# Recurrence and ternary MLP of a small language model: turns started one earlier, split and reordered, second bias added to the residual rows

### What does this kernel compute?

```python
def rmsnorm(x):
    var = jnp.mean(jnp.square(x), axis=-1, keepdims=True)
    return x * jax.lax.rsqrt(var + 1e-06)

def activation_quant(x):
    scale = 127.0 / jnp.clip(jnp.max(jnp.abs(x), axis=-1, keepdims=True), EPS, None)
    return jnp.clip(jnp.round(x * scale), -128, 127) / scale

def bitlinear(x, w, b):          # values: activation_quant(rmsnorm(x)) @ weight_quant(w).T + b
    ...

h = h + recurrence(layernorm(h))             # out = scan of k * v; layernorm; @ Wo
n = layernorm(h)
h = h + bitlinear(gelu(bitlinear(n, w1, b1)), w2, b2)   # 256 -> 1024 -> 256
```

### What was edited?

The ternary MLP's turns begin at b = SEAM = 13, one turn of the recurrence sooner. PE's turn comes in two parts: first down(u - 1) and the first half (t = 0) of up(u + 2), then h_transposes(u), the second half of up(u + 2) and x_transposes(u + 3); in the seam the recurrence's turn stands between the two. ScalarE's turn of the recurrence comes in two parts, lead and trail, with the ternary turn between them from b = 15 on. ScalarE does scaled_rows after squares, no longer before. POOL adds b2 to the rows of H ahead of time (biased_rows of tile u + 2, once h_integers of tile u + 1 is done), and VectorE's finish multiplies down's result, adds these rows and writes the output tile; the tile fin and POOL's addition behind finish are gone.

```diff
--- before.py
+++ after.py
@@ -2132,16 +2132,18 @@
                                          scale=-1.0)
             m.then_inc(xc_ready, 1)
 
-        def turn(b):
+        def lead(b):
             staged(key_evac, b + 1)
             staged(summed, b - 2)
             staged(affine, b - 1)
             staged(centred, b - 3)
             staged(shifted, b + 3)
+
+        def trail(b):
             staged(out_normalise, b)
             staged(normalise, b + 4)
 
-        return turn
+        return lead, trail
 
     def vector(dve):
 
@@ -2255,7 +2257,6 @@
     hf = sb("hf", [P, NT, F], F32)
     hi = sb("hi", [P, NT, F], BF16)
     hT = sb("hT", [P, NT, FJ, P], BF16)
-    fin = sb("fin", [P, NT, D], F32)
     res = sb("res", [P, 2, NT, D], F32)
     psX, psT = banks["X"].rearrange("p k t -> p (k t)"), banks["T"]
     psH = banks["early"][:, :, :].rearrange("p (t c) f -> p t (c f)", t=NT)
@@ -2268,7 +2269,7 @@
     h_ready, ss2_ready, am2_ready, rs2_ready, seam2 = (s_(n) for n in ("h_ready", "ss2_ready", "am2_ready", "rs2_ready", "seam2"))
     c2_chain, fac2_ready, deq2_ready, h_used = (s_(n) for n in ("c2_chain", "fac2_ready", "deq2_ready", "h_used"))
     hi_ready, ht_done, ht_ready, d_done = (s_(n) for n in ("hi_ready", "ht_done", "ht_ready", "d_done"))
-    fin_ready, sum_ready = (s_(n) for n in ("fin_ready", "sum_ready"))
+    hb_ready, sum_ready = (s_(n) for n in ("hb_ready", "sum_ready"))
     stored = [s_(f"stored{i}") for i in range(2)]
 
     def staged(stage, n):
@@ -2308,11 +2309,14 @@
         pool.memset(split[:, :, :], 0.0).then_inc(consts, 1)
         pool.wait_ge(consts, 1)
 
-        def finish(u):
-            pool.wait_ge(fin_ready, u + 1)
-            need(pool, stored[u % 2], 16 * (u // 2))
-            pool.tensor_tensor(res[:, u % 2, :, :], H[:, u * NT:(u + 1) * NT, :], fin[:, :, :], ALU.add
-                               ).then_inc(sum_ready, 1)
+        def biased_rows(u):
+
+            pool.wait_ge(xi_ready, u + 1)
+            need(pool, hi_ready, u)
+            h = H[:, u * NT:(u + 1) * NT, :]
+            d = b2[:, :]
+            pool.tensor_tensor(h, h, bass.AP(tensor=d.tensor, offset=d.offset, ap=[d.ap[0], [0, NT], d.ap[1]]), ALU.add
+                               ).then_inc(hb_ready, 1)
 
         def h_root(u):
             pool.wait_ge(ss2_ready, u + 1)
@@ -2339,7 +2343,7 @@
                 split_scales(pool, 1)
             staged(h_root, u + 1)
             staged(h_scales, u + 1)
-            staged(finish, u - 1)
+            staged(biased_rows, u + 2)
 
         return turn
 
@@ -2355,21 +2359,20 @@
             pe.transpose(psX[:, KB * T:KB * T + P], split[:, u * NT:(u + 1) * NT, :].rearrange("p t s -> p (t s)"), identb[:, :]
                          ).then_inc(xt_done, 1)
 
-        def up(u):
+        def up(u, t):
             pe.wait_ge(xt_ready, u + 1)
             if u == 0:
-                for read in ("xs_ready", "key_ready", "kv_ready", "o_ready"):
+                for read in (("xs_ready", "key_ready") if t == 0 else ("kv_ready", "o_ready")):
                     pe.wait_ge(rec[read], B)
-            for t in range(NT):
-                need(pe, h_ready, (u - 1) * NT + t + 1)
-                rows = slice(t * (P // NT), (t + 1) * (P // NT))
-                for c in range(F // 512):
-                    out = psH[:, t, c * 512:(c + 1) * 512]
-                    for kb in range(KB):
-                        pe.matmul(out, xT[:, kb * T + t * P:kb * T + (t + 1) * P], w1[:, kb, c * 512:(c + 1) * 512],
-                                  start=(kb == 0), stop=False)
-                    m = pe.matmul(out, xT[rows, KB * T:KB * T + P], b1[rows, c * 512:(c + 1) * 512], start=False, stop=True)
-                m.then_inc(up_done, 1)
+            need(pe, h_ready, (u - 1) * NT + t + 1)
+            rows = slice(t * (P // NT), (t + 1) * (P // NT))
+            for c in range(F // 512):
+                out = psH[:, t, c * 512:(c + 1) * 512]
+                for kb in range(KB):
+                    pe.matmul(out, xT[:, kb * T + t * P:kb * T + (t + 1) * P], w1[:, kb, c * 512:(c + 1) * 512],
+                              start=(kb == 0), stop=False)
+                m = pe.matmul(out, xT[rows, KB * T:KB * T + P], b1[rows, c * 512:(c + 1) * 512], start=False, stop=True)
+            m.then_inc(up_done, 1)
 
         def h_transposes(u):
             pe.wait_ge(hi_ready, u + 1)
@@ -2384,7 +2387,7 @@
 
         def down(u):
             pe.wait_ge(ht_ready, u + 1)
-            need(pe, fin_ready, u)
+            need(pe, sum_ready, u)
             if u == 0:
                 pe.wait_ge(rec["res"], B)
             for t in range(NT):
@@ -2394,17 +2397,23 @@
 
         def turn(u):
             staged(down, u - 1)
-            staged(up, u + 2)
+            staged(lambda n: up(n, 0), u + 2)
+
+        def rest(u):
+            if u < 0:
+                staged(x_transposes, u + 3)
             staged(h_transposes, u)
-            staged(x_transposes, u + 3)
-
-        return turn
+            staged(lambda n: up(n, 1), u + 2)
+            if u >= 0:
+                staged(x_transposes, u + 3)
+
+        return turn, rest
 
     def scalar(act):
 
         def xt_evac(u):
             act.wait_ge(xt_done, u + 1)
-            need(act, up_done, u)
+            need(act, up_done, u * NT)
             nc.scalar.activation(xT[:, :], psX[:, 0:KB * T + P], ACT.Copy).then_inc(xt_ready, 1)
 
         def scaled_rows(u):
@@ -2435,11 +2444,14 @@
             nc.scalar.activation(hT[:, :, :, :], psT[:, :, :, :], ACT.Copy).then_inc(ht_ready, 1)
 
         def turn(u):
+            if u < 0:
+                staged(scaled_rows, u + 3)
             staged(ht_evac, u - 1)
             staged(xt_evac, u + 2)
             staged(gelu, u + 1)
-            staged(scaled_rows, u + 3)
             staged(squares, u + 1)
+            if u >= 0:
+                staged(scaled_rows, u + 3)
 
         return turn
 
@@ -2490,17 +2502,21 @@
         def finish(u):
             dve.wait_ge(d_done, u + 1)
             dve.wait_ge(deq2_ready, u + 1)
-            need(dve, sum_ready, u)
+            dve.wait_ge(hb_ready, u + 1)
+            need(dve, stored[u % 2], 16 * (u // 2))
             for t in range(NT):
                 c = u * NT + t
-                m = dve.scalar_tensor_tensor(fin[:, t, :], psY[:, t, :], deq2[:, c:c + 1], b2[:, :],
+                m = dve.scalar_tensor_tensor(res[:, u % 2, t, :], psY[:, t, :], deq2[:, c:c + 1], H[:, c, :],
                                              ALU.mult, ALU.add)
-            m.then_inc(fin_ready, 1)
+            m.then_inc(sum_ready, 1)
 
         def turn(u):
+            if u < 0:
+                staged(quantise, u + 3)
             staged(h_integers, u)
             staged(h_limits, u + 1)
-            staged(quantise, u + 3)
+            if u >= 0:
+                staged(quantise, u + 3)
             staged(finish, u - 1)
 
         return x_scales, turn
@@ -2526,7 +2542,8 @@
         qnt = quantised_mlp(nc, sem, ctx, H, k, banks)
         rec = recurrence(nc, sem, ctx, H, k, banks, qnt)
         ter = ternary_mlp(nc, sem, ctx, H, out, k, banks, qnt, rec)
-        BEHIND, SEAM = 4, B - 2
+        BEHIND, SEAM = 4, B - 3
+        FIRST, LAST = -3, B + BEHIND - 1 - SEAM - 3
 
         def turns(recur, think, at_seam=None, at_end=None):
 
@@ -2537,8 +2554,8 @@
                 if at_end is not None and b == B + BEHIND - 1:
                     at_end()
                 if b >= SEAM:
-                    think(b - SEAM - 3)
-            for u in range(B + BEHIND - SEAM - 3, B + 1):
+                    think(b - SEAM + FIRST)
+            for u in range(LAST + 1, B + 1):
                 think(u)
 
         with nc.Block() as block:
@@ -2557,17 +2574,40 @@
             def _(pe):
                 first_half, second_half = qnt["tensor"](pe)
                 recur, think = rec["tensor"](pe), ter["tensor"](pe)
+                think, rest = think
                 first_half()
                 second_half(recur)
-                turns(recur, think)
+                for b in range(B + BEHIND):
+                    recur(b)
+                    if b > SEAM:
+                        rest(b - SEAM + FIRST - 1)
+                    if b >= SEAM:
+                        think(b - SEAM + FIRST)
+                rest(LAST)
+                for u in range(LAST + 1, B + 1):
+                    think(u)
+                    rest(u)
 
             @block.scalar
             def _(act):
                 first_half, second_half = qnt["scalar"](act)
                 first_half()
-                recur, think = rec["scalar"](act), ter["scalar"](act)
+                (lead, trail), think = rec["scalar"](act), ter["scalar"](act)
+
+                def recur(b):
+                    lead(b)
+                    trail(b)
+
                 second_half(recur)
-                turns(recur, think)
+                for b in range(B + BEHIND):
+                    lead(b)
```

(7 more changed lines are left out.)

### Where does the old version spend its time?

One profiled execution on the slowest core, in us unless ns is written; L12 is line 12 of the kernel. 1 busy time (PEld: TensorE's weight loads), 2 busy tenths in 40 slices (PEclk: granted clock), 3 DMA queues, 4 the chain that ended last, 5 costly groups with the idle time before them and its releaser, 6 DMA issues. The chain is left out here.

```text
span 1953.0 us, 37041 instructions
## 1 busy us (share of the span) xinstructions
PE 1781.2 (91%) x11650; PEld 1320.6 (68%) x11650; DVE 1323.5 (68%) x4486; ACT 1208.6 (62%) x3351; POOL 510.9 (26%) x827
## 2 busy tenths in 40 slices
PE   5999999999999999959999799999997667998786
PEld 4788888888888888836666467767775235886343
DVE  5666666666666666633413378888886899997896
ACT  3565555665555655522222179899897777885886
POOL 6222221222221122130000133333332003342554
PEclk9999999999999999979999999999999888999898
DMA  8200000000000000042000000000000000000001
GB/s 204 32 1 2 0 1 0 1 0 1 0 1 0 0 1 0 1 149 80 0 1 1 1 2 1 0 0 0 0 0 1 1 1 1 1 1 1 17 34 38
DMA packets 17212, 27.94 MB, mean 14 GB/s; under 512 B 3024, under 2 KB 13904, under 8 KB 16720
## 3 DMA queue, kind: packets, MB, share of 16 engines
q1 hardware_dynamic: 15568, 22.53, 3.3%
q0 software_dynamic: 1536, 4.20, 1.8%
HBM read 22.52 MB, written 4.19 MB: 14 GB/s over the span
## 5 line engine op out<-in xcount | busy, mean ns | idle before, releaser
L505 ACT ACTIVATE t_pr<-t_sm,t_nmx 128x256 f32<-128x256 f32 x512 | 253.2, 497 | 89.1 <-DVE t_nmx L366 89.1
L366 DVE CUSTOM_DVE_ANT_0 t_sm<-t_ring,t_mask 128x256 f32<-128x256 f32 x512 | 181.5, 420 | 149.8 <-issue 99.7
L258 PE MATMUL t_ring<-t_xT,t_wqk 128*128 128x256 f32 x1024 | 234.2, 382 | 0.7 <-ACT t_xT L522 0.7
L514 ACT ACTIVATE t_at<-t_ring,t_bv 128x256 f32<-128x256 f32 x128 | 53.6, 470 | 255.2 <-PE t_ring L303 255.2
L258 PEld LDWEIGHTS t_ring<-t_xT,t_wqk 128*128 128x128 f32 x1024 | 191.6, 192 | 24.8 <-ACT t_xT L522 1.1
L902 ACT ACTIVATE m_hid<-m_psH,m_bias 128x512 f32<-128x512 f32 x64 | 44.0, 687 | 176.5 <-PE m_psH L824 176.5
L383 DVE TENSOR_SCALAR t_pr<-t_pr,t_rsu 128x256 f32<-128x256 f32 x512 | 146.7, 351 | 4.5
L1600 ACT ACTIVATE r_pr<-r_sm,r_nmx 128x256 f32<-128x256 f32 x256 | 130.3, 509 | 14.4 <-DVE r_nmx L1474 14.4
L824 PE MATMUL m_psH<-m_xT,m_w 128*128 128x512 f32 x256 | 123.5, 606 | 8.3 <-ACT m_xT L894 8.3
L528 ACT ACTIVATE t_pT<-t_ring 128x512 f32<-128x512 f32 x256 | 129.1, 581 | 0.0
L278 PE MATMUL t_ring<-t_qk 64*128 64x256 f32 x1024 | 128.1, 389 | 0.8 <-DVE t_qk L375 0.8
(11 more groups left out here) (313 smaller groups left out, 4002.6 us busy)
## 6 DMA issues: line engine op xcount, KB each, us to landing
out_dram<-b_res SPq DMA_DIRECT2D x16, 256.0 KB, 2.1
m_w<-in_mlp_W_dram SPq DMA_DIRECT2D x2, 1024.0 KB, 6.3
m_braw<-in_ter_w_dram SPq DMA_DIRECT2D x2, 1024.0 KB, 14.1
t_tokb<-in_tok_x_dram SPq DMA_DIRECT2D x1, 1920.0 KB, 12.6
t_wqk<-in_tok_Wq_dram SPq DMA_DIRECT2D x4, 256.0 KB, 4.4
t_wqk<-in_tok_Wk_dram SPq DMA_DIRECT2D x4, 256.0 KB, 5.0
t_wv<-in_tok_Wv_dram SPq DMA_DIRECT2D x4, 256.0 KB, 5.3
t_wo<-in_tok_Wo_dram SPq DMA_DIRECT2D x1, 1024.0 KB, 8.1
```

The costliest lines, as they stand in the source:

```text
L258: m = pe.matmul(out[:, j * T:(j + 1) * T], wqk[:, u, j, k, i * P:(i + 1) * P], xT[:, k, :], start=(k == 0), stop=(k == KB - 1))
L366: m = dve.tensor_tensor_reduce(sm[:, i, j, :], ps_in[:, t * T:(t + 1) * T], mask[:, par, t, :], -1.0, UNSET, ALU.add, ALU.min, nmx[:, i, j ...
L505: m = nc.scalar.activation(pr[:, par, i, j, :], sm[:, i, j, :], ACT.Exp, bias=nmx[:, i, j:j + 1], scale=-1.0, accum_out=su[:, i, j:j + 1])
```

### How fast was the old version?

| | us |
|---|---|
| median of 3 runs | 1956.03 |
| the profiled execution, its own time | 1954.92 |
| its span | 1953.0 |
| PE busy in the span | 1781.2 |
| DVE busy | 1323.5 |
| ACT busy | 1208.6 |
| POOL busy | 510.9 |
| 1880 to 1900 us: busy PE / DVE / ACT / POOL, of 20 | 16.57 / 18.30 / 17.66 / 10.45 |
| 1790 to 1800 us: busy PE / DVE / ACT / POOL, of 10 | 7.42 / 6.53 / 3.69 / 2.61 |
| 1800 to 1810 us: busy PE / DVE / ACT / POOL, of 10 | 8.46 / 3.72 / 8.13 / 1.48 |
| 1810 to 1820 us: granted PE clock, share of 2.4 GHz | 0.66 |

### What happened to the run time?

New time over old: 0.9954, so close to no change.

The changed kernel takes 1947.32 us (median of 5 runs, 1943.81 to 1948.33), the kernel before beside it 1955.89 us (5 runs, 1954.91 to 1957.26). The ratio is 0.9954 with a 95% interval of 0.9939 to 0.9968: faster by 8.6 us, where 19.9 were forecast, and 2.3 us above the forecast range.

What follows compares the result with a forecast made beforehand. A ring through VectorE, PE and ScalarE was taken to set the 8.21 us period, with ScalarE's work and PE's order binding afterwards. Gains of 10.5 + 8 + 1.4 = 19.9 us gave 1936 us, range 1928 to 1945.

Steps and rivals of the forecast that it cites:

- Steady turns: Tiles 0 to 15: multiplication freed of POOL's addition, PE's wait filled; 8.21 to 7.5 us per tile, 10.5 us won.
- Seam: Between recurrence and ternary tiles: earlier first up and gelu bring the first gelu about 9 us forward; 8 us counted.
- End: After the last tile: POOL's last addition, 1.26 us, and its handoff are gone; 1.4 us won.
- The strongest way to the other side: Recurrence's last outputs wait about 4 us in each of four turns, scales 1.3 us per tile; about 1965 us.

### Why was the prediction wrong?

**Steady turns, forecast 8.21 to 7.5 us per tile and 10.5 us in all: near in size, right in its reason for the late tiles, and in part by luck.** The mean over the 15 tiles is 7.58 us, and the gain 9.4 us. The forecast said that POOL's addition beside VectorE's multiplication cost 1.04 us and that ScalarE's own 7.25 us per tile would then bind; the multiplication fell from 2.49 to 1.45 us, the late period is 7.17 us, and ScalarE is busy 19.94 of 20 us there. What the forecast did not see is that neither part wins alone. With the second bias moved alone the period stayed at exactly 8.21 us and the kernel took 1953.42 us against 1956.12; with the new orders alone the period was 7.90 us and the kernel took 1954.75 us. Two rings of nearly equal length had to be shortened together: that of PE and ScalarE (hidden transposes, their copy, down, up), and that of VectorE and POOL (multiply, round, maximum, scales), 8.21 and 7.90 us long in these two runs. From tile 0 to tile 15 the bias alone won 1.0 us, the orders alone 2.9, both 9.4.

**The mean hides that next to nothing was won early.** That it came near 7.5 us is the luck: tiles 0 to 5 took 43.1 us after and 43.5 before, and nearly the whole steady gain, 9.0 us, is in tiles 5 to 15, whose period went below the 7.5. The forecast's 8.21 us is a mean of unequal tiles too: the first two took 9.03 and 9.86 us before, eleven took 8.21, and the last two 6.24 and 7.65. With the ring of VectorE and POOL now short, POOL's one-off splitting of the scales lies on it and makes one tile 9.60 us long; the tile behind it took 9.50 us, as PE's granted clock fell to 0.50 while PE had just waited 2.23 us.

**Seam, forecast 8 us won: wrong, and this is the step that failed.** It said that with the first up begun a turn sooner and gelu ahead of the recurrence's trailing stages the first gelu would come 9 us earlier, and that the rest would follow it. Counted from a common point of the two traces the first gelu came 2.9 us earlier, the second 5.4 us later, and the first hidden transposes 1.6 us later. Idle time of VectorE and ScalarE was taken for room to be filled, but it was time spent waiting on a chain, and the chain got longer: the last recurrence output came 3.5 us later, behind a rounding that waited 2.68 us for PE, and the second half of tile 1's up came behind a recurrence turn of PE that waited for ScalarE and ran at half clock.

The runs show it. With the ternary turns begun one turn later again the kernel took 1943.04 us; with PE's turn undivided in the seam 1941.60 us, with the first hidden transposes 2.8 us earlier; with ScalarE's order in the seam put back 1943.36 us; and with the whole seam as before 1943.43 us. The changed kernel took 1947.32 us. So the new seam was worth about -4 us instead of +8, a swing of 12 us that covers the whole miss: 19.9 - 12 = 8 us, and 8.6 us were measured. In the seam itself, up to the first hidden transposes, it lost 1.6 us; the rest of the 4 us falls behind it, in the tiles up to tile 5, which took 2.2 us longer than in the kernel with the whole seam as before. The gains of the parts do not add up, as each alone gives back about the whole: PE's turn undivided brought the second gelu 3.0 us and the first transposes 2.8 us forward, the later start 1.9 and 1.0 us, ScalarE's order put back 0.5 us and 0.6. In the trace of that last kernel the seam is nearly as slow as it was, and 2.2 of the 2.3 us that it is ahead at the end are one tile behind the seam, in which PE's clock stayed full.

**End, forecast 1.4 us: right,** 1.5 us (8.88 to 7.34 us from the last hidden transposes to the last instruction).

**The strongest way to the other side,** 1965 us, supposed that gelu and squares hold up the recurrence's last outputs on ScalarE and that the bias added on POOL delays the scales. It did not come about: the added rows on POOL cost nothing beside the maximum. Its first half did come about, once: the last normalisation of the recurrence began 146.8 us from the common point, behind gelu and squares of tile 0, and 140.3 us with ScalarE's old order, and yet that order brought the first hidden transposes only 0.6 us forward. Its sum does not come out either: about 4 us in each of four turns and 1.3 us in each tile are some 35 us, not 9.

**Main cause of the measured outcome.** The kernel is 8.6 us faster because its late tiles take 7.17 us instead of 8.21. That takes both the second bias added ahead and the new orders on PE and ScalarE: the kernel won 2.7 us with the first alone, 1.4 us (hardly clear of noise) with the orders and the new seam alone, and 12.6 us with the bias and the orders and the old seam (1943.43 against 1956.06). About 4 us of that are given back in the seam and the tiles behind it.

**What stays open.** How much of the 4 us is the seam's order, and how much the clock that fell behind it, was not separated. In the trace of the changed kernel PE's clock fell behind the turn in which POOL splits the scales, and the tile there took 9.50 us. With ScalarE's old order, and with the start one turn later, it did not fall, and that tile took 7.30 us; with PE's turn undivided and with the whole seam as before it fell too, and the tile took 8.18 and 8.21 us. So the fall does not belong to the new seam alone. The one run of the changed kernel at 1943.81 us had a mean granted clock of 0.977, the four at 1946.6 to 1948.3 had 0.972 to 0.974. That some of the 4 us is this fall is likely, but was only argued. Single traces are also apart by something else: the common point, up to which all these kernels have the same code, lies at 1658.2 to 1658.7 us in five of the eight traces and at 1661.0 to 1661.5 in the other three, and no run tells why.

### What carries over to other kernels?

Before an engine's turn is cut in two, look at what will stand between the halves: a turn of another phase that itself waits turns the second half, and all that is in order behind it, into its hostage. Add up every ring that is within a microsecond of the period; if two are, changes to one look worthless until the other is shortened too. And put idle time in a seam down as a gain only after following which wait ends last there.

### What did the runs show of the hardware?

An addition on GpSimd of 128x512 (two inputs in SBUF) beside VectorE's tensor_scalar of 128x1024 f32 took 1.72 us instead of 1.28 and made the two multiplications 2.49 us instead of 1.45; beside a tensor_reduce of 128x2048 f32 neither changed (1.28 and 2.28 us). By the Trainium skill (SBUF — State Buffer, Who interferes with whom) the two engines share one port pair that is locked for a whole instruction; the trace agrees, as a single multiplication that began inside POOL's addition took 1.75 us instead of 0.73 and ended 0.54 us behind it. The addition in its turn, begun 0.22 us into the pair's first multiplication, took 0.43 us longer than its 1.28.

PE's granted clock fell from full to 0.50 after a stretch in which PE had waited 2.23 us for VectorE's rounding, and the tile behind took 9.50 us. The same place in the five kernels that have both the second bias added ahead and the new orders, each from one trace:

```
                               PE's wait    lowest clock    tile behind
                               there, us    behind it       it, us
changed kernel                 2.23         0.50            9.50
PE's turn undivided            2.22         0.50            8.18
whole seam as before           1.79         0.50            8.21
ScalarE's old order            2.22         1.00            7.30
start one turn later           2.48         1.00            7.30
```

The clock stayed at 0.50 for about 6 us in the first, and for 3 to 4 us in the next two. The longest wait was followed by no fall and the shortest by one, so the length of this wait does not tell which it will be; what does is not shown.
